# Two graph layers: reordering step 0's norm, mean subtraction and exponentials, and the last output projection

### Which function is being tuned?

```python
h = jnp.maximum(_layernorm(x, axis=-1), 0.0)
# L0
output = h @ weight; q = h @ wq; k = h @ wk
alpha = jnp.einsum('bno,bmo->bnm', q, k)
alpha = jnp.maximum(alpha, 0.0) * (graph != 0).astype(alpha.dtype)
alpha = jax.nn.softmax(alpha, axis=1)
x = x + jnp.einsum('bnm,bmo->bno', alpha, output)
h = jnp.maximum(_layernorm(x, axis=-1), 0.0)
# L1, 16 heads of 32
q = heads(h @ Wq + bq); k = heads(h @ Wk + bk); v = heads(h @ Wv + bv)
scores = jnp.einsum('bhqd,bhkd->bhqk', q, k) * scale
scores = jnp.where(mask[:, None] == 0, -jnp.inf, scores)
attn = jax.nn.softmax(scores, axis=-1)
x = x + out @ Wo + bo
```

### What does the change do?

In step 0 alone, VectorE forms the second norm's input and statistics ahead of mask 7 and of unit 4's normalising, applies the norm right after unit 4's, and takes row maximum 7 after the low halves of h. GpSimd subtracts the means of pair 2 before it takes the inverse root of the second norm. ScalarE computes unit 7's exponentials behind the copies of units 4 to 6. In all other steps the order of these engines stays. After the last step, TensorE finishes the output projection of graph 0 before that of graph 1.

```diff
@@ gpsimd step
                 if more2:
                     inverse_root(g + 2, 0)
-                if not prev:
-                    inverse_root(g + 1, 1)
-                if more2:
                     centre(g + 2)
-                if prev and more:
+                if more:
                     inverse_root(g + 1, 1)
@@ scalar step
-                exp_scores(g, 7)
+                if prev:
+                    exp_scores(g, 7)
                 if not more:
                     copy_v(g, 0, 1)
                 copy_probsT(g, 4)
                 copy_probsT(g, 5)
                 copy_probsT(g, 6)
+                if not prev:
+                    exp_scores(g, 7)
@@ vector step
                 row_max(g, 5)
                 mask_scores(g, parity, 6)
-                normalise(g, 4)
-                row_max(g, 6)
-                if more:
+                if not prev:
+
+                    row_max(g, 6)
                     residual0(n, 1 - parity, 0)
-                mask_scores(g, parity, 7)
-                if more:
                     residual0(n, 1 - parity, 1)
                     graph_stats(1, n, xs[:, 1 - parity], 0)
                     graph_stats(1, n, xs[:, 1 - parity], 1)
                     mean_var_eps(1, n)
-                row_max(g, 7)
-                if not more:
-                    residual1(g - 1, 1 - parity, 1, o_bank)
-                if more:
+                    mask_scores(g, parity, 7)
+                    normalise(g, 4)
                     norm_apply(1, n, xs[:, 1 - parity], xn1)
-                normalise(g, 5)
-                normalise(g, 6)
-                if more:
+                    normalise(g, 5)
+                    normalise(g, 6)
                     lo_h1(n, 0)
                     lo_h1(n, 1)
+                    row_max(g, 7)
+                else:
+                    normalise(g, 4)
+                    row_max(g, 6)
...
                 normalise(g, 7)
@@ tensor, after the last step
-            for c in (2, 3):
-                project_last_o(pairs - 1, 0, c, c + 1)
-                project_last_o(pairs - 1, 1, c, c + 1)
+            for b in range(PAIR):
+                for c in (2, 3):
+                    project_last_o(pairs - 1, b, c, c + 1)
```

More of the change, by code:

```diff
@@ L785, in step @@
                     mean_var_eps(1, n)
-                row_max(g, 7)
-                if not more:
-                    residual1(g - 1, 1 - parity, 1, o_bank)
-                if more:
+                    mask_scores(g, parity, 7)
+                    normalise(g, 4)
                     norm_apply(1, n, xs[:, 1 - parity], xn1)
-                normalise(g, 5)
-                normalise(g, 6)
-                if more:
+                    normalise(g, 5)
+                    normalise(g, 6)
                     lo_h1(n, 0)
                     lo_h1(n, 1)
+                    row_max(g, 7)
+                else:
+                    normalise(g, 4)
+                    row_max(g, 6)
+                    if more:
+                        residual0(n, 1 - parity, 0)
+                    mask_scores(g, parity, 7)
+                    if more:
+                        residual0(n, 1 - parity, 1)
+                        graph_stats(1, n, xs[:, 1 - parity], 0)
+                        graph_stats(1, n, xs[:, 1 - parity], 1)
+                        mean_var_eps(1, n)
+                    row_max(g, 7)
+                    if not more:
+                        residual1(g - 1, 1 - parity, 1, o_bank)
+                    if more:
+                        norm_apply(1, n, xs[:, 1 - parity], xn1)
+                    normalise(g, 5)
+                    normalise(g, 6)
+                    if more:
+                        lo_h1(n, 0)
+                        lo_h1(n, 1)
                 normalise(g, 7)
```

### What did one profiled run look like?

How to read it: one execution, slowest core, us unless ns; L and a number is a source line. 1 busy time by engine, 2 the same in 40 slices (tenths; PEclk the granted TensorE clock), 3 DMA queues, 4 the chain that set the end, 5 groups by cost and what they waited for, 6 DMA issues and landing times.

```text
span 1512.3 us, 35169 instructions
## 1 busy us (share of the span) xinstructions
PE 1502.4 (99%) x12980; PEld 1322.4 (87%) x12980; DVE 994.3 (66%) x2127; ACT 905.4 (60%) x3117; POOL 194.0 (13%) x133
## 2 busy tenths in 40 slices
PE   9999999999999999999999999999999999999998
PEld 5888888998888988889988889888899888898887
DVE  5765676665776656766657766567666577665665
ACT  4655565665665655655656656556556566565566
POOL 0111111011111111110111111111101111111100
PEclk9999999999999999999999999999999999999999
DMA  6211121111211121111112111111111111112000
GB/s 218 73 32 53 52 50 47 36 40 49 56 42 42 35 55 49 52 45 36 40 49 56 42 42 35 54 50 51 47 37 39 49 56 42 42 35 55 21 15 29
DMA packets 65349, 73.50 MB, mean 49 GB/s; under 512 B 21168, under 2 KB 37552, under 8 KB 65328
## 3 DMA queue, kind: packets, MB, share of 16 engines
q1 hardware_dynamic: 63600, 72.95, 16.9%
q10 hardware_dynamic: 1728, 0.27, 0.1%
HBM read 56.37 MB, written 16.84 MB: 48 GB/s over the span
## 4 chain that ended last, share of the span: by engine, by line
PE 95%; issue 2%; DVE 1%; DMA 1%; ACT 0%; SPq 0%; POOL 0%; DVEq 0%; POOLq 0%
PE banks L829 12%; PE banks L818 12%; PE banks L830 12%; PE banks L831 12%; PE banks L819 11%; PE banks L817 11%; PE banks L972 8%; PE banks L944 5%; PE banks L983 4%; PE banks L878 4%; PE banks L893 3%; PE banks L841 2%; DMA probs<-in_L_gnn_wk 1%; DMA probs<-in_L_gnn_Wo 0%; PE banks L1029 0%
## 5 line engine op out<-in xcount | busy, mean ns | idle before, releaser
L447 ACT ACTIVATE probs<-probs,nmax 128x128 f32<-128x128 f32 x1024 | 398.1, 398 | 60.4 <-DVE nmax L658 59.7
L653 DVE SCALAR_TENSOR_TENSOR probs<-banks,mask_add 128x512 f32<-128x512 f32 x256 | 169.9, 685 | 167.6 <-PE banks L983 165.4
L447 ACT ACTIVATION_READ_ACCUMULATOR probs<-probs,nmax 128x1 f32 x1024 | 201.2, 196 | 0.0
L665 DVE TENSOR_TENSOR probs<-probs,rsums 128x512 f32<-128x512 f32 x256 | 177.2, 692 | 8.7
L658 DVE TENSOR_REDUCE nmax<-probs 128x4 f32<-128x512 f32 x256 | 171.3, 679 | 0.2
L454 ACT ACTIVATE probs<-banks 128x512 f32<-128x512 f32 x256 | 144.4, 593 | 21.4 <-PE banks L972 19.5
L829 PE MATMUL banks<-hT_hi,wq_hi 128*128 128x256 f32 x512 | 149.9, 293 | 0.0
L829 PE MATMUL banks<-hT_hi,m_hi 128*128 128x256 f32 x512 | 146.9, 287 | 0.8 <-DVE hT_lo L614 0.6
L972 PE MATMUL banks<-ident,probs 128*128 128x128 f32 x1024 | 145.9, 276 | 0.0
L830 PE MATMUL banks<-hT_lo,wq_hi 128*128 128x256 f32 x512 | 143.7, 281 | 0.0
L831 PE MATMUL banks<-hT_hi,wk_lo 128*128 128x256 f32 x512 | 143.5, 280 | 0.0
(11 more groups left out here) (102 smaller groups left out, 3652.4 us busy)
## 6 DMA issues: line engine op xcount, KB each, us to landing
x_in_sb<-in_x SPq DMA_DIRECT2D x32, 512.0 KB, 3.4
out_x<-xs SPq DMA_DIRECT2D x31, 512.0 KB, 3.9
xT_sb<-in_xT SPq DMA_DIRECT2D x30, 512.0 KB, 3.3
norm_row<-norm_rows SPq DMA_DIRECT2D x30, 256.0 KB, 4.9
adj_sb<-in_adj SPq DMA_DIRECT2D x32, 128.0 KB, 2.2
adjT_sb<-in_adjT SPq DMA_DIRECT2D x32, 128.0 KB, 2.3
probs<-in_L_gnn_wq SPq DMA_DIRECT2D x4, 256.0 KB, 5.8
probs<-in_L_gnn_wk SPq DMA_DIRECT2D x4, 256.0 KB, 7.2
```

Source lines behind the costliest of these rows:

```text
L447: last = nc.scalar.activation(probs[:, u, j], probs[:, u, j], ACT.Exp, bias=nmax[:, u, j:j + 1], accum_out=sums[:, u, j:j + 1])
L653: nc.vector.scalar_tensor_tensor(probs[:, u], banks[:, 0:HC, i * P:(i + 1) * P], SCALE, mask_b, ALU.mult, ALU.add).then_inc(score_masked, 1)
L665: nc.vector.tensor_tensor(probs[:, u], probs[:, u], rsums[:, u].rearrange("p (h a) -> p h a", a=1).to_broadcast([P, HC, P]), ALU.mult).the ...
```

### How long did it take before?

| what | value |
|---|---|
| time, median of 3 runs | 1515.19 us (1512.96 to 1516.01) |
| profiled execution | 1514.26 us, span 1512.3 us |
| TensorE (PE) busy | 1502.4 us (99%) |
| VectorE (DVE) busy | 994.3 us (66%) |
| ScalarE (ACT) busy | 905.4 us (60%) |
| GpSimd (POOL) busy | 194.0 us (13%) |
| PE in the chain that ended last | 95% |
| granted TensorE clock, 59.60 to 91.94 us / 91.94 to 137.20 us | 0.95 / 1.00 |
| one mask of scores (line 653) / row maximum (line 658) / normalising multiply (line 665), mean | 685 / 679 / 692 ns |
| norm_row's DMA, median from issue to landing | 4.9 us |

### Did it help?

Change in run time: -0.31%.

The changed kernel takes 1509.37 us (median of 7 runs, 1508.78 to 1510.35) against 1514.54 us before (1512.71 to 1516.01): a ratio of 0.9969, 95% interval 0.9959 to 0.9979. The profiled span went from 1512.3 to 1507.1 us.

What follows compares the result with a forecast made beforehand. The prediction took TensorE to bound the kernel. It summed 3.4 (wait) + 1.3 (clock) + 0.1 (tail) to about 4.8 us, so 1515.19 becomes 1510.4 us, range 1508.2 to 1512.8.

Steps and rivals of the forecast that it cites:

- TensorE sets the time, so step 0's gain stays: Whole kernel: TensorE is busy nearly all the span, so the loop returns neither a saving nor a loss of step 0.
- a longer wait: Step 0: centre or late row_max 7 holds rstd or probs 7, TensorE waits longer, 1517 us; slower had chance 0.03.
- only a part of the gain: Step 0: the transposes of probs wait on normalise 6, about 1512.5 us; called more likely than slower, no own chance.
- The overlap of GpSimd's mean subtraction with the norm costs about 1.9 us, the late start the rest: Step 0, norm_apply: centre beside it costs about 1.9 us, the late start the rest; the whole 3.38 us wait should go.
- The mean subtraction is harmless where it moves: Step 0, GpSimd: centre now runs before 72.5 us, where VectorE has no large TENSOR_SCALAR.
- The norm's result (xn1) near 75.3 us: Step 0, VectorE: xn1 is ready near 75.3 us, just before TensorE finishes its value projections at 75.7.
- The wait costs 1.2 to 1.6 us of clock behind it: Step 0, TensorE's transposes after the wait: without it, another 1.2 to 1.6 us saved; 1.3 in the sum.
- The exponentials of unit 7 leave the way of the copies at no visible cost: Step 0, ScalarE: the move helps the next query projections at no visible cost; no size given.
- The tail gives 0.1 to 0.2 us: After the last step: finishing graph 0 earlier frees graph 1's residual addition only 0.1 to 0.2 us sooner; 0.1 summed.

### Why the kernel became faster, and where the prediction was right and wrong

The main cause: in step 0 TensorE no longer waits 3.38 us for the second norm, and so, in the executions traced, no longer runs at half clock behind that wait. Step 0, from the start of mask 6 to the next scores, fell from 23.44 to 18.35 us; the rest of the kernel, 1417.87 us from those scores to the end of the last addition, did not change. Of the 5.09 us gained in step 0, 3.57 lie ahead of the transposes of the norm's result (the wait, and 0.2 us more) and 1.52 from their start on, most of it clock. The time fell from 1514.54 to 1509.37 us.

**TensorE sets the time, so step 0's gain stays: right.** TensorE waited nowhere in the loop's later steps before, and nothing took the 5.09 us back. The forecast was 4.8 us gained, from a median of 1515.19 us in three executions to 1510.4; 5.2 us came, from 1514.54 in seven. Neither of the two rivals, a longer wait or only a part of the gain, came about: in the changed kernel the inverse root waited for VectorE's statistics and not for the mean subtraction, and no transpose of probabilities waited.

**The overlap of GpSimd's mean subtraction with the norm costs about 1.9 us, the late start the rest: right.** With only GpSimd's two instructions swapped in the kernel before, the kernel took 1511.95 us, the norm took 1.01 us instead of 3.01 and the wait fell from 3.38 to 1.37 us, by 2.01 us. With everything of the change but that swap the kernel took 1511.33 us: the norm took 3.06 us although it began earlier, and step 0 was 1.79 us longer than with it. So neither half is enough: VectorE's earlier start needs the swap, and the swap leaves 1.37 us for the earlier start. In that last run the mean subtraction ran from 74.06 to 76.97 us and the first of the two norm instructions took 2.60 us from 74.64, to 77.24. It began 0.58 us after GpSimd and ended 0.27 us after it; in the kernel before it began 0.07 us after GpSimd and ended 0.28 us after it. An end that follows GpSimd's so closely fits an instruction that is held until GpSimd is done better than one that runs slower beside it. The Trainium skill ("SBUF — State Buffer", Who interferes with whom) states that a `tensor_scalar` in a 2-port mode and a GpSimd operation take a shared port pair as an exclusive lock, and that the second to start blocks until the first is done; both ends agree.

**The mean subtraction is harmless where it moves, since VectorE has no large TENSOR_SCALAR there: right in outcome, too narrow as a reason.** Swapped alone, it met unit 4's normalising multiply, a TENSOR_TENSOR of two SBUF operands, which took 1.31 us instead of 0.69. In the changed kernel that multiply stands at 73.54 us, 3.6 us behind the end of the subtraction, and kept its 0.69 us. How close the two come depends on when the transfer of norm_row lands, which releases the subtraction: it ended 1.5 us after the start of mask 6 in the changed kernel's trace, and 2.9 us after it with the swap alone. The multiply's old place, 2.2 us after that start, lies between: moving it behind the statistics cleared the way for a late subtraction, and in the changed kernel's trace the old place would have been free too. The same section of the Trainium skill says that a VectorE instruction with two SBUF inputs contends with a GpSimd instruction that reads SBUF; the multiply's 1.31 us agrees.

**The norm's result (xn1) near 75.3 us, just ahead of TensorE: right.** It was ready at 75.15 us, and its transposes began at 75.40 us, right behind the value projections, whose last matrix multiplication began at 75.17 us. The whole wait went.

**The wait costs 1.2 to 1.6 us of clock behind it: right in size for the trace, but it is only mostly the clock, and no fixed price.** Before, TensorE stood empty from 75.67 to 79.04 us, and the granted clock was 0.50, which is 1.2 GHz, from 80 to 82 us; after, it was 1.00, 2.4 GHz. From the first transpose to the first query projection TensorE took 3.44 us before and 2.23 after, 1.21 less, and from there to the scores 9.46 against 9.15, another 0.31. When the wait was filled with other matrix multiplications, the clock stayed at 1.00, the twelve transposes of probabilities fell from 2.77 to 1.74 us, and step 0 was 1.18 us shorter though the norm came no earlier. The changed kernel's twelve take 1.47 us. So of their gain of 1.30 us about 1.03 is clock; the last 0.27 is not, since it was still missing at full clock. It fits the normalising of unit 6, which the last four of the twelve need. Eight transposes take 0.87 us at full clock, so those four could begin near 77.1 us in the changed kernel and near 81.0 with the wait filled (an estimate); the normalising ended at 76.77 and at 81.19 us. This was not tried by itself. Waits of 1.37 us, with the swap alone, and 1.32 us, without the swap, left the clock at 1.00 in the trace and as the mean of all ten executions of each. And the price differed from one execution of the kernel before to the next: the 7 of 31 with a mean clock of 1.000 had a median of 1513.31 us, the 11 with 0.998 one of 1516.01, 2.7 us more. Only one was traced, with 1514.26 us and 0.999, between the two, so where the clock fell in the others is not shown. That the traced one lay so near the median is luck. The Trainium skill ("TensorE: Matmul & The Clock Gate", Part 1) calls the half rate the default, which activity releases; the trace agrees, as the clock fell behind the empty stretch and rose again under the work that followed.

**The exponentials of unit 7 leave the way of the copies at no visible cost: right that it costs nothing, but it had no price in the sum.** With row maximum 7 moved behind the low halves of h, those exponentials can't start before 78.8 us. Put back ahead of the copies, with the rest of the change in place, they held the copies: TensorE waited 0.74 us for these, step 0 was 1.01 us longer, and the kernel took 1510.57 us. So the late row maximum needs this move, and without it would cost 1.0 us; the prediction named the help but gave it no number.

**The tail gives 0.1 to 0.2 us: wrong, 0.0.** The prediction took the two additions back to back, 1.39 us, for a queue that the reordering would shorten. Graph 1's addition already followed the last matrix multiplication: from that one's start to the end of the addition it is 1.20 us before (1508.61 to 1509.81) and 1.20 after (1503.45 to 1504.65). Finishing graph 0 some 0.7 us sooner lay off the path.

### What carries over to other kernels?

When an instruction takes several times its usual duration once, in one step, suspect a collision: look for what another engine ran beside it, and move that to a place where the first engine runs nothing that it stretches, two-operand instructions included. A wait of a TensorE that is busy otherwise is worth its length and, where the rows behind it show a lower clock, that as well: price the second part by the next step's rows at full clock, and take the mean clock of several executions to see how far it varies. When a reordering makes one producer late, find the in-order engine that will now hold others behind it, and move that consumer too.

### What did the runs show of the hardware that was not expected?

GpSimd's 2.4 us subtraction stretched two kinds of VectorE instruction that began after it: a TENSOR_SCALAR of one SBUF tensor, 0.54 to 2.55 us, and a TENSOR_TENSOR of two, 0.69 to 1.31 us. It left at their usual times a mask (one operand in PSUM, the rows' `banks`) and a row maximum, 0.68 and 0.69 us in the changed kernel, and two residuals with one operand in PSUM, 1.27 us together, where unit 7's exponentials were put back.

It worked the other way too. Without GpSimd's swap the multiply of two SBUF tensors began at 74.03 us and the subtraction at 74.06: the multiply kept its 0.69 us and the subtraction took 2.91 us. Each time the one that began second was stretched.

Filling the wait with unneeded matrix multiplications made its own step 1.18 us shorter and the kernel 2.2 us longer. The trace has two VectorE stalls of 3.3 and 3.6 us some 690 and 1290 us later, with no releaser that it names; TensorE waited 2.7 us in all behind them. Their cause is open.
